# Moving the channel sums behind the third panel, fourteen panels beside the LayerNorm, and another order of products at the start of h2

**Trace summary.** How to read it: one execution, slowest core, us unless ns; L and a number is a source line. 1 busy time by engine, 2 the same in 40 slices (tenths; PEclk the granted TensorE clock), 3 DMA queues, 4 the chain that set the end, 5 groups by cost and what they waited for, 6 DMA issues and landing times.

```text
span 2956.4 us, 36590 instructions; the slowest of 8 cores (2949.9 to 2956.4 us)
## 1 busy us (share of the span) xinstructions
PE 2906.6 (98%) x13592; PEld 1317.2 (45%) x13592; DVE 1168.9 (40%) x1484; ACT 536.1 (18%) x837; POOL 266.5 (9%) x470
## 2 busy tenths in 40 slices
PE   6999999999999999999999999999999999999999
PEld 3444444444444444444444444444444444444444
DVE  3366232443333633333323662224434435344312
ACT  3325201111111111111123341011111111111100
POOL 1000100001111000001001011000000000000010
PEclk9999999999999999999999999999999999999999
DMA  7544844456777755557544457444555556555552
GB/s 149 85 79 72 130 112 90 67 87 113 115 115 119 126 93 95 93 94 216 132 104 83 75 86 122 127 73 68 91 91 91 91 97 110 91 91 91 91 185 86
DMA packets 108125, 305.07 MB, mean 103 GB/s; under 512 B 11440, under 2 KB 19248, under 8 KB 107696
## 3 DMA queue, kind: packets, MB, share of 16 engines
q0 software_dynamic: 75552, 243.36, 49.6%
q1 hardware_dynamic: 32400, 59.37, 6.4%
HBM read 504.60 MB, written 33.03 MB: 182 GB/s over the span
## 4 chain that ended last, share of the span: by engine, by line
PE 90%; DVE 3%; DVEq 3%; DMA 2%; issue 1%; ACT 1%; SPq 0%; ACTq 0%
PE bk L679 51%; PE bk L615 10%; PE bk L739 7%; PE bk L548 7%; PE bk L633 4%; PE bk L666 4%; PE bk L650 4%; PE bk L576 3%; DVE ab L1044 1%; DVEq L1043 1%; ACT stg L896 1%; DMA ab<-x 1%; DVEq L1006 1%; DVE ab L1046 1%; DMA ab<-c 0%
## 5 line engine op out<-in xcount | busy, mean ns | idle before, releaser
L679 PE MATMUL bk<-ab 128*128 128x512 bf16 x7168 | 1553.0, 380 | 8.2 <-DVE ab L1094 8.0
L679 PEld LDWEIGHTS bk<-ab 128*128 128x128 bf16 x7168 | 702.3, 98 | 858.2 <-issue 16.1
L615 PE MATMUL bk<-ab 128*128 128x512 bf16 x2048 | 447.5, 381 | 3.4 <-DVE ab L1053 2.0
L906 ACT ACTIVATE ab<-af,params_s 128x512 bf16<-128x512 f32 x196 | 141.5, 722 | 1070.2 <-DVE af L1128 599.8
L615 PEld LDWEIGHTS bk<-ab 128*128 128x128 bf16 x2048 | 200.3, 98 | 250.3 <-issue 13.1
L548 PE MATMUL bk<-ab 128*128 128x512 bf16 x1024 | 226.8, 382 | 2.2 <-ACT ab L833 1.3
L739 PE MATMUL bk<-ab 128*128 128x512 bf16 x1024 | 223.0, 379 | 1.5 <-ACT ab L833 1.2
L1053 DVE SCALAR_TENSOR_TENSOR ab<-bk,params_s,stg 128x512 bf16<-128x512 f32 x128 | 93.8, 749 | 219.4 <-PE bk L615 177.1
L896 ACT ACTIVATE stg<-bk,params_s 128x512 bf16<-128x512 f32 x128 | 85.0, 682 | 428.9 <-PE bk L615 428.8
L548 PEld LDWEIGHTS bk<-ab 128*128 128x128 bf16 x1024 | 100.6, 99 | 124.1 <-issue 5.9
L739 PEld LDWEIGHTS bk<-ab 128*128 128x128 bf16 x1024 | 99.9, 98 | 121.6 <-issue 3.0
(11 more groups left out here) (75 smaller groups left out, 1521.8 us busy)
## 6 DMA issues: line engine op xcount, KB each, us to landing
ab<-h1T POOLq DMA_DIRECT2D x128, 512.0 KB, 6.1
ab<-h2T POOLq DMA_DIRECT2D x128, 512.0 KB, 5.5
ab<-w12T POOLq DMA_DIRECT2D x64, 512.0 KB, 5.2
ab<-inprojT POOLq DMA_DIRECT2D x32, 512.0 KB, 11.0
ab<-w3b POOLq DMA_DIRECT2D x32, 512.0 KB, 10.8
ab<-x SPq DMA_DIRECT2D x17, 512.0 KB, 9.6
ab<-convP POOLq DMA_DIRECT2D x16, 512.0 KB, 9.7
af<-x SPq DMA_DIRECT2D x32, 256.0 KB, 3.4
```

The costliest lines, as they stand in the source:

```text
L615: ins = tensor.matmul(bk[bank][:, :], pan[:, w, k, :], xn(k, t), start=(k == 0), stop=(k == HC - 1))
L679: ins = tensor.matmul(bk[bank][:, :], wpan(s, 16)[:, k, :], src(k), start=(k == 0), stop=(k == 15))
L906: scalar.activation(dst, src, AF.Gelu, bias=0.0, scale=params[:, base + mm:base + mm + 1]).then_inc(inc, 1)
```

**Starting point.**

- time, median of 3 runs: 2959.89 us
- the profiled execution's own time: 2957.92 us
- its span on the slowest core: 2956.4 us
- spans of the eight cores: 2949.9 to 2956.4 us
- TensorE matmul busy: 2906.6 us (98%)
- VectorE busy: 1168.9 us (40%)
- ScalarE busy: 536.1 us (18%)
- GpSimd busy: 266.5 us (9%)

**Reference program.**

```python
xn = _layernorm(x)
# attention branch
p = xn @ in_proj_w.T                     # 1024 -> 4096
h, gate = p[..., :2048], silu(p[..., 2048:])
h = (causal_grouped_conv(h, conv_w) + conv_b) * gate      # 4 taps, 8 groups
hn = layernorm(h) * ln_g + ln_b          # over 2048 channels
m = silu(hn @ fc_w.T + fc_b) @ cproj_w.T + cproj_b        # 2048 -> 1024 -> 2048
attn = (m + h) @ out_w.T                 # 2048 -> 1024
# FFN branch
f = silu((xn @ w1.T) * s1) * ((xn @ w2.T) * s2)           # 1024 -> 4096
f = gelu((f @ h1.T) * sh1)               # 4096 -> 4096
f = gelu((f @ h2.T) * sh2)               # 4096 -> 4096
out = x + attn + (f @ w3.T) * s3         # 4096 -> 1024
```

**Change tried.** Stats moves from behind panel 0 to behind panel 2, so that the panels beside the LayerNorm are 3 to 13 and their number NA is 14 instead of 12; the PSUM banks and waits of panels 1 to 4 follow. Step j = 16, the first of h2, runs P2, P5, P6 instead of P6, P5, P2 (P2 multiplies weights and activations as they are, P5 and P6 sums of them), and VectorE's order at j = 15 and 16 follows. Four of the sixteen bf16 copies of the w3 weights are requested ahead of the cproj weights, the others four steps earlier than before. Two of the nine token tiles of the first pass are requested on ScalarE's queue instead of SyncE's, and ScalarE runs one Ln on a constant before the first tile's.

```diff
-NA = 12
-LN_PER_PANEL = (0,) + (3,) * 10 + (2,)
+NA = 14
+LN_PER_PANEL = (0, 0, 0) + (3,) * 10 + (2,)
...
+QUAD_ORDER = ("P6", "P5", "P2", "P7", "P1 of the next", "P4", "P3")
+QUAD_ORDER_16 = ("P2", "P5", "P6", "P7", "P1 of the next", "P4", "P3")
...
-    return 4 * (0 if m == 0 else (m - 1) % 2) + col
+    return 4 * (m % 2 if m < 3 else (m - 1) % 2) + col
...
+    def c11_row(j):
+        return row(5) if j == 16 else row(j % 2)
...
+            if p == 0:
+                for i in range(4):
+                    copy_w3(i)
             for i in range(8):
                 gpsimd.wait_ge(t_fc, 16 * p + 8 + i + 1)
                 load2(R_CP + i, p, cproj_d[2 * i:2 * i + 2])
...
-                if p == 0 and j < 18:
-                    i = j - 2
-                    gpsimd.dma_start(out=w3b_d[2 * i:2 * i + 2], in_=w3_d[2 * i:2 * i + 2]).then_inc(d_w3c, 16)
+                if p == 0 and j < 14:
+                    copy_w3(j + 2)
...
-        for i in range(9):
+        for i in (0, 2, 4, 5, 6, 7, 8):
             load_x(0, i)
...
         def stats(p):
...
-            else:
-                tensor.wait_ge(v_w3, 16 * p)
+            tensor.wait_ge(v_hh, 64 * p + 4)
...
+            if j == 16:
+                p2(p, j)
+                p5(p, j)
+                p6(p, j)
+            else:
+                p6(p, j)
+                p5(p, j)
+                p2(p, j)
...
-            panel(p, 0)
-            stats(p)
-            for m in range(1, NA):
+            for m in range(NA):
                 panel(p, m)
+                if m == 2:
+                    stats(p)
...
+        for i in (1, 3):
+            scalar.dma_start(out=xstage(0, i), in_=x_d[HALO + i * 128:HALO + i * 128 + 128, :]).then_inc(d_x[i], 16)
+        scalar.wait_ge(d_consts, 16)
+        scalar.activation(statr[:, 8:9], consts[:, 2:3], AF.Ln, bias=EPS, scale=1.0)
         rstd(0, 0)
...
             for t in range(2):
                 split(0, t)
+            panel_out(p, 0)
             for c in range(4):
                 sum_sq(p, 7, c)
             for t in range(2):
                 split(1, t)
-            panel_out(p, 0)
+            panel_out(p, 1)
+            panel_out(p, 2)
             ln_rows(p)
...
                     u3_c22(p, j)
                     for b in range(2):
                         tsum3(1, b)
-                    vector.drain()
-                    for b in range(2):
-                        tsum2(1, b)
+                    c21(p, j)
                     vector.wait_ge(d_rl[2], 16 * (2 * p + 1))
                     tsum1(1, 2)
                     tsum3(1, 2)
-                    vector.drain()
-                    tsum2(1, 2)
+                    c12(p, j)
                     s2(p, j + 1)
-                    c21(p, j)
-                    c12(p, j)
                     vector.wait_ge(d_rl[3], 16 * (2 * p + 1))
                     tsum1(1, 3)
                     tsum3(1, 3)
-                    vector.drain()
-                    tsum2(1, 3)
+                    tsum2(1, 0)
                     vector.wait_ge(a_c12, 32 * p + 16)
                     tsum1(1, 4)
                     tsum3(1, 4)
                     vector.drain()
-                    tsum2(1, 4)
+                    for b in range(1, 5):
+                        tsum2(1, b)
```

More of the change, by code:

```diff
@@ L90, in prod @@
         return base if j == 0 else base + 7 * (j - 1) + 5
-    step = {"P6": 1, "P5": 2, "P2": 3, "P7": 4, "P4": 6, "P3": 7}[which]
+    order = QUAD_ORDER_16 if j == 16 else QUAD_ORDER
+    step = order.index(which) + 1
     if j == 31 and step > 5:
@@ L307, in load2, with copy_w3 @@
                              in_=src.rearrange("c p f -> p c f")).then_inc(d_w[i % 8], 16)
+        def copy_w3(i):
+            gpsimd.dma_start(out=w3b_d[2 * i:2 * i + 2], in_=w3_d[2 * i:2 * i + 2]).then_inc(d_w3c, 16)
         gpsimd.dma_start(out=identb[:, :], in_=identf_d).then_inc(d_ident, 16)
@@ L603, in panel @@
                         tensor.wait_ge(a_halo, 8)
-                elif m == 2:
+                elif m == 4:
                     tensor.wait_ge(v_var, 2 * (p + 1))
@@ L610, in panel @@
                 elif m == 1:
-                    tensor.wait_ge(v_hh, 64 * p + t + 1)
+                    if p > 0:
+                        tensor.wait_ge(v_w3, 16 * p)
+                    else:
+                        tensor.wait_ge(a_xn, 9)
+                elif m == 3:
+                    tensor.wait_ge(v_hh, 64 * p + 2 * 2 + t + 1)
                 else:
@@ L688, in p1 @@
                 tensor.wait_ge(v_hh, 64 * p + 59)
+            elif j == 17:
+                tensor.wait_ge(v_c11, g)
             else:
@@ L693, in p1, with p6, p5, p2 @@
             product(p, j, "P1", s, lambda k: act_in(layer, 0, k))
+        def p6(p, j):
+            g = 32 * p + j
+            first = j % 16 == 0
+            tensor.wait_ge(v_s2, g + 1)
+            if j == 0:
+                tensor.wait_ge(v_hh, 64 * p + 62)
+            elif j == 16:
+                tensor.wait_ge(v_c21, g)
+            else:
+                tensor.wait_ge(v_c22, g)
+            product(p, j, "P6", WX[j % 2], lambda k: tq(T2, k, k + 1),
+                    (v_t2, 5 * (2 * p + j // 16)) if first else None)
+        def p5(p, j):
+            g = 32 * p + j
+            first = j % 16 == 0
+            tensor.wait_ge(v_s1, g + 1)
+            if j > 0:
+                tensor.wait_ge(a_p1, g + 1)
+            product(p, j, "P5", WV, lambda k: tq(T1, k, k + 1),
+                    (v_t1, 5 * (2 * p + j // 16)) if first else None)
+        def p2(p, j):
+            g = 32 * p + j
+            layer = j // 16
+            tensor.wait_ge(d_w[WW], h_count(p, WW, j))
+            if j == 16:
+                tensor.wait_ge(v_c22, g)
+                tensor.wait_ge(a_c21, g)
+            elif j > 0:
+                tensor.wait_ge(v_c21, g)
+            product(p, j, "P2", WW, lambda k: act_in(layer, 1, k))
         def quad(p, j):
@@ L699, in quad @@
             tb = 5 * (2 * p + layer)
-            tensor.wait_ge(v_s2, g + 1)
-            if j == 0:
-                tensor.wait_ge(v_hh, 64 * p + 62)
-            else:
[L704 to L715, removed]
+            if j == 16:
+                p2(p, j)
+                p5(p, j)
+                p6(p, j)
+            else:
+                p6(p, j)
+                p5(p, j)
+                p2(p, j)
             tensor.wait_ge(v_s3, g + 1)
@@ L726, in quad @@
             tensor.wait_ge(v_s4, g + 1)
-            tensor.wait_ge(v_c11 if j < 31 else v_u4, g + 1)
             if j == 16:
+                tensor.wait_ge(v_u2, g + 1)
                 tensor.wait_ge(a_c22, g)
+            else:
+                tensor.wait_ge(v_c11 if j < 31 else v_u4, g + 1)
             product(p, j, "P3", WX[j % 2], lambda k: act_in(layer, 2, k))
@@ L911, in quad_out @@
             scalar.wait_ge(v_c11, g + 1)
-            gelu(act_out(layer, 0, m), row(j % 2), layer, m, a_c11)
+            gelu(act_out(layer, 0, m), c11_row(j), layer, m, a_c11)
             scalar.wait_ge(v_c22, g + 1)
@@ L943, in _ @@
             panel_silu(p, 0)
+            panel_silu(p, 1)
+            panel_silu(p, 2)
             ln_rstd(p)
             i = 0
-            for m in range(1, NA):
+            for m in range(3, NA):
                 panel_silu(p, m)
@@ L1127, in c11 @@
             vector.wait_ge(t_p, prod(p, j, "P2"))
-            vector.tensor_tensor(row(j % 2), bank_of(p, j, "P2"), row(j % 2), ALU.add).then_inc(v_c11, 1)
+            if j == 16:
+                vector.wait_ge(d_scr[2], 16 * 5 * (p + 1))
+            vector.tensor_tensor(c11_row(j), bank_of(p, j, "P2"), row(j % 2), ALU.add).then_inc(v_c11, 1)
         def u3_c22(p, j):
@@ L1220, in _ @@
             for j in range(32):
[L1221 to L1224, removed]
-                    s1_s3(p, j + 1)
-                c11(p, j)
+                if j == 16:
+                    c11(p, j)
+                    u2(p, j)
+                    u4(p, j)
+                    s4(p, j)
+                    s1_s3(p, j + 1)
+                else:
+                    u2(p, j)
+                    s4(p, j)
+                    u4(p, j)
+                    if j < 31:
+                        s1_s3(p, j + 1)
+                    c11(p, j)
                 if j == 15:
```

**Effect.** Change in run time: -0.68%.

Before the change the kernel took 2959.4 to 2959.9 us (three runs), after it 2939.2 and 2940.1 us: a ratio of 0.9932, 95% interval 0.9903 to 0.9961, or 20 us off.

A forecast was written before the change was run, and what follows sets the result against it. TensorE, busy for 98% of the span, was taken to bound the kernel, so only joint losses could return: 8 us at the channel sums, 10 at h2, 2 at the start, 20 in all, giving 2940 us, likely between 2931 and 2955.

The forecast's parts named there:

- three joints: Channel-sum matmuls behind panel 0, start of h2, and kernel start: the only places where the change could return lost time.
- Channel sums: Matmuls behind panel 0: some 9 us lost over both passes; 8 us won, short waits at the last panels remaining.
- Start of h2: TensorE's wait for VectorE there: 12.8 us lost in both passes; 10 us won, next block's first product waiting a little.
- Start: Token loads, 21.92 us of the chain: a second queue moves no fewer bytes; 2 us won.
- The other side: Copies delay cproj loads, new VectorE waits in LN and h2 use up the rest: about 2965 us, within 2% (0.98).

**Why the prediction came out right.**

**The outcome's main cause is the removal of two gaps on TensorE, each in both passes: the one in front of the channel sums and the one at the start of h2.** With only the channel sums moved and fourteen panels the kernel took 2949.0 us (9.0 off), with only the new order of the first step of h2 2950.1 (8.0 off), with only the two tiles on the second queue and the early Ln 2956.5 (2.3 off). Together that is 19.3, and the whole change measured 20.2 (2959.9 to 2939.7 us). The intervals of the second and the third part include no change; for the second the trace decides, where its waits are gone in both passes, for the third it stays open.

*The size of the whole.* The prediction read from the busy matmuls, 0.216 us apart, that only lost time at three joints could come back, and summed 8, 10 and 2 us to 2940 us. The change gave 2939.2 and 2940.1. That it hit so closely is in part luck: by the trace the two joints gave 9.2 and 10.6 us, the start nothing on the slowest core, and 1.9 us were lost again, most of it in a wait of cproj that the sum had no term for.

*Channel sums: 8 us predicted, 9.0 measured alone, 4.8 + 4.4 by the trace of the full change.* The split sums are ready when TensorE arrives, the 7.2 us of waiting are gone, and the stretch runs at a granted clock of 1.00 instead of 0.91. The prediction took 8 of some 9 us because a panel beside the LayerNorm takes VectorE and ScalarE longer (7.65 us, 7.64 by the rows) than TensorE (6.9). That held as well: the last panels start 7.64 us apart, at the pace of VectorE and ScalarE, and their waits rose from 2.0 to 4.1 us. What the prediction did not see is that the two added panels are the cause of much of this: with the sums behind panel 2 and twelve panels the kernel took 2945.4 us, 3.6 less than with fourteen and the same sums (2949.0), and fc still waited for nothing new. VectorE loses 0.7 us on TensorE with every panel that carries three LayerNorm steps. With two panels fewer in front of fc, two of these waits are gone in each pass (1.8 us instead of 4.2 over both), and fc, whose first half needs only half of the LayerNorm, covers the remaining steps.

*Start of h2: 10 us predicted, 8.0 measured alone, 5.1 + 5.5 = 10.6 by the trace of the full change.* The prediction let h2 begin with products of stored activations, so that TensorE works while VectorE makes its sums. That is what the trace shows: the last activation that P2 multiplies is ready at 987.0 us, before h1 ends on TensorE at 988.9. The waits there fell from 8.0 to 2.3 us. The small new wait that it foresaw, that of the next block's first product, is there with 1.2 and 1.1 us in the two passes. VectorE's order is the condition: with TensorE's new order and VectorE's old one at the last step of h1 P2 waited 6.15 us, and the kernel took 2961.7 us beside 2958.9 before, no gain. The part alone gains less than in the full change because the last four w3 copies then still run beside the reload of the stored quarter, and P5 or P6 waits 0.7 to 2.8 us on four of eight cores in pass 0; putting the copies back into the full change brought such waits back on four cores.

*Start: 2 us predicted, 2.3 measured alone, 0.0 on the slowest core of the full change's trace.* Whether this term was sized rightly stays open. That a second queue moves no more bytes held: the DMA engines were busy for nearly all of the first 39 us, and core 5 moved 214 GB/s there before and 213 after, at a DMA share of 0.95 and 0.96. The Trainium skill's page "DMA: Bandwidth & Descriptors", section "Issuing engines are not separate DMA queues", says that transfers started from several engines run on the same DMA engines and save only the time it takes to issue them; these two figures agree. With two tiles on a queue of their own, the first tile came later. VectorE took up the first tile at 11.48 us instead of 7.67 on the slowest cores (7 after, 5 before), then went through the tiles almost without waiting, and stood at the last one at 31.39 instead of 31.43:

```profile
11.48 0.69 DVE L1031 BATCH_NORM_STATS2 bn<-ab 128x6 f32<-128x512 f32 x1 [11.48 <-DMA ab<-x]
...
28.19 0.69 DVE L1031 BATCH_NORM_STATS2 bn<-ab 128x6 f32<-128x512 f32 x1 [0.38 <-DMA ab<-x]
...
31.39 0.69 DVE L1031 BATCH_NORM_STATS2 bn<-ab 128x6 f32<-128x512 f32 x1 [0.21 <-DMA ab<-x]
```

These are three first-half statistics of the changed kernel's timeline. In all VectorE waited 12.1 us for tiles after, 11.5 of them for the first, and 13.2 before, 7.7 of them for the first. With the change of the start alone the first long run of projections began 1.4 us earlier on the mean of the cores, with the full change 0.6; how much of that reaches the time stays open.

*The other side.* The prediction feared that the copies ahead of the cproj weights would delay them and, with new waits for VectorE, use up the gain; the 2965 us that it named for this came from no sum. They do delay them: the median time to landing is 23.1 us, against 7.1 with the copies put back to where they were, and cproj waits 1.7 us on the slowest core. The same page of the Trainium skill, section "Two DMAs through the same engine are not ordered", says that within one queue of one DMA engine descriptors start in order; loads that land later behind the copies agree with it. But it is a trade, and a small one. With the copies back in steps 2 to 17 cproj waits on no core, the reload is late on four, and the time is 2939.7 and 2940.5 us. How the two would compare to a microsecond, side by side, was not measured.

**What to carry to other kernels.**

A kernel that is 98% busy on one engine still has its joints, and their worth can be read beforehand: matmuls in the stretch times their undisturbed spacing, taken from its length, which adds the lower clock behind a gap to the gap itself. Moving work in front of a gap pays when the engine that feeds the joint also gets the new order; here TensorE's new order without VectorE's gained nothing. Count what the filler brings along, too: two more panels beside the LayerNorm cost 3.6 us, because VectorE and ScalarE (7.64 us a panel) and not TensorE (6.9) set the pace there.

**What the runs showed of the hardware that was not expected.**

A wait of 1.2 us at the start of h2 left the granted clock at 1.00 in its stretch, whereas behind a wait of 6.15 us there it was 0.50 for the next 5.5 us, with weight loads 0.43 us apart. Four copies from device memory to device memory, 512 KB written each, took a median of 30.5 us to land while weight loads shared their queue, and the loads behind them landed 16 us later than with the copies moved elsewhere (23.1 against 7.1 us).
